# A graph layer's edge stage: a ring of twelve quads of gathered rows in place of eight, with the index copies put among the gathers

## What was changed

The ring holds twelve quads. GpSimd goes by groups of four quads, sixteen gathers. In the middle of a group, behind its eighth gather, it waits for the products of the next group's slots and copies the next group's sixteen index columns; at the start of a group it waits for the copy made there. VectorE's loop body, which goes once round the ring, becomes twelve quads, and the loop that has to run before the late pieces of `e4` are waited for has eight rounds in place of twelve, the same 96 quads.

```diff
 W = 32
 W8 = 8
 CHECKS = 8
-RING = 8
+RING = 12
+GROUP = 4
 ROUNDS = QUADS // RING
 REST = QUADS - ROUNDS * RING
 QE = QT * P
 CH = QE // 2
-E4_ROUNDS = 12
+E4_ROUNDS = 8
 E4_FIRST = E4_ROUNDS * RING * QT
 E4_PIECES = 8
 E4_PIECE = (TILES - E4_FIRST) // E4_PIECES
...
         def _(pool):
             miss = pool.value_load(m.misses[0:1, 0:1], min_val=0, max_val=CHECKS * P)
 
-            def pair(I, v, free):
-
-                q = I * RING + 2 * v
+            def copy_indices(I, v, quads, free):
+
                 if free:
-                    pool.wait_ge(prod_ready, q + 2 - RING)
-                    pool.sem_inc(prod_seen, 1)
-                nc.gpsimd.tensor_copy(idx[:, 2 * QT * v:2 * QT * v + 2 * QT], m.src[:, ds(q * QT, 2 * QT)]).then_inc(idx_ready, 1)
-                pool.wait_ge(idx_ready, RING // 2 * I + v + 1)
-                pool.sem_inc(prod_seen, 1)
-                for j in range(2 * QT * v, 2 * QT * v + 2 * QT):
+                    pool.wait_ge(prod_ready, I * RING + GROUP * v + quads - RING)
+                slots = slice(QT * GROUP * v, QT * (GROUP * v + quads))
+                nc.gpsimd.tensor_copy(idx[:, slots], m.src[:, ds((I * RING + GROUP * v) * QT, QT * quads)]).then_inc(idx_ready, 1)
+
+            def group(I, v, quads, following, free):
+
+                pool.wait_ge(idx_ready, RING // GROUP * I + v + 1)
+                pool.sem_inc(idx_seen, 1)
+                for j in range(QT * quads):
+                    slot = QT * GROUP * v + j
                     nc.gpsimd.indirect_dma_start(
-                        out=rows[:, j, :], out_offset=None, in_=m.h,
-                        in_offset=bass.IndirectOffsetOnAxis(ap=idx[:, j:j + 1], axis=0)).then_inc(rows_loaded[j // QT], 16)
+                        out=rows[:, slot, :], out_offset=None, in_=m.h,
+                        in_offset=bass.IndirectOffsetOnAxis(ap=idx[:, slot:slot + 1], axis=0)).then_inc(rows_loaded[slot // QT], 16)
+                    if following and j == QT * quads // 2 - 1:
+                        last = v == RING // GROUP - 1
+                        copy_indices(I + 1 if last else I, 0 if last else v + 1, following, free)
 
             with pool.If(miss == 0):
-                for v in range(RING // 2):
-                    pair(0, v, False)
-                with pool.Fori(1, ROUNDS) as I:
-                    for v in range(RING // 2):
-                        pair(I, v, True)
-                for v in range(REST // 2):
-                    pair(ROUNDS, v, True)
+                copy_indices(0, 0, GROUP, False)
+                for v in range(RING // GROUP):
+                    group(0, v, GROUP, GROUP, v == RING // GROUP - 1)
+                with pool.Fori(1, ROUNDS - 1) as I:
+                    for v in range(RING // GROUP):
+                        group(I, v, GROUP, GROUP, True)
+                for v in range(RING // GROUP):
+                    group(ROUNDS - 1, v, GROUP, GROUP if v < RING // GROUP - 1 else min(GROUP, REST), True)
+                for v in range(-(-REST // GROUP)):
+                    group(ROUNDS, v, min(GROUP, REST - GROUP * v), max(0, min(GROUP, REST - GROUP * (v + 1))), True)
             with pool.Else():
                 with pool.Fori(0, TILES) as t:
                     pool.wait_ge(g_idx, t + 1)
```

More of the change, by code:

```diff
@@ L438, in edge_block @@
         idx_ready = sem("idx_ready")
-        prod_seen = sem("prod_seen")
+        idx_seen = sem("idx_seen")
         loads_seen = sem("loads_seen")
```

## The program it belongs to

```python
hid = silu(edge_scalars @ fc_w1 * _inv(R))
w1, w2, w3, w4, w5 = jnp.split(hid @ fc_w2 * _inv(FC_HID), [64, 128, 160, 192], axis=-1)
es, ev = h_s[edge_src], h_v[edge_src]                 # the gather
m_s1 = w1 * es * e0
m_s2 = w4 * einsum('eci,ei->ec', ev, e1) * _inv(3)
m_v1 = (w2 * es)[:, :, None] * e1[:, None, :]
m_v2 = w3[:, :, None] * ev * e0[:, :, None]
m_v3 = w5[:, :, None] * cross(ev, e1[:, None, :]) * _inv(2)
agg_s = segment_sum(concat([m_s1, m_s2]), edge_dst) * inv_nn
agg_v = segment_sum(concat([m_v1, m_v2, m_v3], axis=1), edge_dst) * inv_nn
out = layernorm(x + gated(x @ sc + agg @ lin2))
```

## Baseline

| what | value |
|---|---|
| time, median of 3 (lowest, highest) | 6533.09 us (6499.48, 6541.71) |
| the profiled execution: its own time, its span | 6522.2 us, 6520.4 us |
| busy: PE, VectorE, ScalarE, GpSimd | 4776.0, 2584.3, 1731.5, 3072.4 us |
| idle of GpSimd before the index copy (L549, 391 copies) | 1761.2 us, of it 1618.4 us to a product (L491) |
| gathers (L553), 3128 of them | 2988.7 us busy, 955 ns each |
| mean granted TensorE clock | 0.856 |

### Profiler output for the unedited kernel

The page is one execution under the profiler, slowest core; times in us unless marked ns, Lnnn a source line. Parts: engine busy times, 40 slices in busy tenths (PEclk is TensorE's granted clock), DMA queues, the critical chain, the costliest instruction groups (busy, mean ns, idle before and its releaser), DMA issues. The chain is left out here.

```text
span 6520.4 us, 80511 instructions
## 1 busy us (share of the span) xinstructions
PE 4776.0 (73%) x17609; PEld 2060.3 (32%) x17609; DVE 2584.3 (40%) x7615; ACT 1731.5 (27%) x5088; POOL 3072.4 (47%) x3529
## 2 busy tenths in 40 slices
PE   8667777777777776677777767776767776777897
PEld 6222222222222222222222222222222222322575
DVE  2333333334333333333333333333433333433456
ACT  2222222222222222222222222222222222222221
POOL 0555545555555555455545545545555455555000
PEclk9888888888888888888888888888888888888998
DMA  5222222222222222222222222222222222222344
GB/s 180 69 72 72 74 69 73 72 73 76 70 73 71 70 71 71 68 70 70 71 69 72 71 68 75 74 70 70 74 71 74 69 73 72 72 72 71 99 130 128
DMA packets 431352, 506.88 MB, mean 78 GB/s; under 512 B 71411, under 2 KB 359568, under 8 KB 430948
## 3 DMA queue, kind: packets, MB, share of 16 engines
q0 software_dynamic: 150144, 256.45, 16.3%
q1 hardware_dynamic: 152658, 133.76, 7.0%
q10 hardware_dynamic: 128530, 116.45, 5.9%
HBM read 426.32 MB, written 80.06 MB: 78 GB/s over the span
## 5 line engine op out<-in xcount | busy, mean ns | idle before, releaser
L553 POOL DMA_INDIRECT rows<-h_table,idx x3128 | 2988.7, 955 | 1201.7 <-issue 967.5
L772 PE MATMUL psg<-tsum,shifts 128*128 128x448 f32 x1564 | 929.1, 682 | 1647.0 <-ACT tsum L605 892.1
L480 DVE TENSOR_TENSOR prod<-psw,rows 128x384 f32<-128x384 f32 (+2 forms) x3128 | 1211.8, 450 | 1586.0 <-PE psw L753 935.4
L600 ACT ACTIVATE aggsb<-psg 32x160 f32<-32x160 f32 x3128 | 923.3, 295 | 2784.9 <-remote 1338.4
L753 PE MATMUL psw<-fc,hid 128*128 128x480 f32 x3128 | 1391.7, 568 | 0.0
L772 PEld LDWEIGHTS psg<-tsum,shifts 128*128 128x128 f32 x1564 | 308.8, 220 | 2097.9 <-issue 1443.1
L549 POOL COPY idx<-src_cols 128x8 int32 (+1 forms) x391 | 82.5, 211 | 1761.2 <-DVE prod L491 1618.4
L774 PE MATMUL psg<-tsum,shifts 128*128 128x448 f32 x1562 | 912.2, 673 | 0.0
L762 PE MATMUL pst_e<-prod,sel 128*32 128x448 f32 x6256 | 890.9, 647 | 0.0
L605 ACT ACTIVATE tsum<-pst_e 128x448 f32<-128x448 f32 x782 | 425.5, 544 | 1220.2 <-remote 1075.5
L753 PEld LDWEIGHTS psw<-fc,hid 128*128 128x128 f32 x3128 | 606.2, 194 | 382.1 <-issue 334.1
(11 more groups left out here) (103 smaller groups left out, 1230.9 us busy)
## 6 DMA issues: line engine op xcount, KB each, us to landing
es<-in_esP ACTq DMA_DIRECT2D x782, 128.0 KB
agg_table<-aggsb SPq DMA_DIRECT2D x782, 80.0 KB
rows<-h_table,idx POOLq DMA_INDIRECT x3128
nag<-agg_table SPq DMA_DIRECT2D x24, 1280.0 KB, 6.1
h_table<-hrow ACTq DMA_DIRECT2D x24, 320.0 KB, 3.7
nxr<-in_x SPq DMA_DIRECT2D x24, 320.0 KB, 6.7
out<-y SPq DMA_DIRECT2D x24, 320.0 KB
e_cols<-in_e4T ACTq DMA_DIRECT2D x8, 686.0 KB
```

Source lines behind the costliest of these rows:

```text
L480: return nc.vector.tensor_tensor(out, w_part, ev, ALU.mult)
L553: nc.gpsimd.indirect_dma_start(out=rows[:, j, :], out_offset=None, in_=m.h, in_offset=bass.IndirectOffsetOnAxis(ap=idx[:, j:j + 1], axis=0 ...
L600: ins = nc.scalar.activation(aggsb[r, b, :], picked(psg[r, :], k), ACT.Copy)
L772: ins = nc.tensor.matmul(psg[:, 0:PW], shifts[:, b, 0, :, :], tsum[:, b, :], start=True, stop=not before)
```

## Measured

Run time went up by 11.6%.

| | before | after |
|---|---|---|
| time, median (lowest, highest), same chip | 6502.84 us (6472.49, 6550.39) | 7262.56 us (7257.41, 7276.26) |
| span of the profiled execution | 6520.4 us | 7264.7 us |
| busy: PE, VectorE, ScalarE, GpSimd | 4776.0, 2584.3, 1731.5, 3072.4 us | 4646.1, 2605.9, 1712.1, 3036.9 us |
| GpSimd idle before the index copies | 1761.2 us | 2707.3 us |
| mean granted TensorE clock | 0.856 | 0.813 |

The kernel is slower, by a ratio of 1.116 (95% interval 1.112 to 1.119), 760 us. No engine is busy for over 1% more; TensorE, ScalarE and GpSimd are busy for less. GpSimd stands idle 946 us longer before its copies, nearly all of it in waits for products.

A forecast was written before the change was run, and what follows sets the result against it. The prediction took the edge stage as bound by a cycle of gather burst, end of stop, product, next burst. Half of at most 320 us of hand-over was counted: 6533 - 160 = 6373, say 6375 us, between 6200 and 6640.

The forecast's parts named there:

- The edge stage is bound by a cycle: Edge stage: GpSimd waits for products, isn't short of time; burst, end of stop, product, next burst; 30.3 us per four quads.
- the stop: ScalarE and VectorE both standing still for about 10 us while gathers run, ending near the end of a burst.
- The hand-over between copy and gathers: GpSimd's 0.81 to 0.83 us between copy and first gather; removing it saves 1.64 us per four quads, 320 us at most.
- half of it comes back at the end: GpSimd's idle time can swallow savings, so half of the 320 us at most is counted: 160 us.
- six quads in hand: GpSimd's wait still lets it restart with six quads in hand; only the peak rises, from eight to ten.
- The strongest way to the other side: Bursts of at least sixteen gathers lengthen the consumers' stop: 32.2 us per four quads, 195 times, +370, about 6900 us.

## Looking back

### Why the prediction was wrong

The prediction said faster, 6375 us in a range of 6200 to 6640; the kernel took 7262.56 us, 11.6% more than before.

The main cause of the outcome: while GpSimd issues gathers in a row (one behind the other, 0.30 us apart), TensorE's signals reach the other engines late from the fifth gather on. An engine that waited for a step of TensorE went on a median of 0.28 us behind it where the step ended before a row's fifth gather, and 14.49 us behind it where it ended between the seventh and the eighth. So only about one quad gets through a row of gathers, whether it has eight or sixteen. The change turned rows of eight (9.78 us with 0.95 quads, and 5.45 us behind) into rows of sixteen (19.90 us with 1.01 quads, and 14.19 us for the other three). Four quads now take 34.1 us where they took 30.3; the difference, 3.8 us times 195 groups, is 740 us, and 760 were measured. The signals' lateness itself is read from the trace; that the length of the rows sets the time was tested by runs.

- "The edge stage is bound by a cycle: a burst, the end of the stop, a product, the next burst." Right. GpSimd was not short of time, and with plain loads by SyncE in place of the gathers the kernel took 0.671 of the time of before.
- "The hand-over between copy and gathers costs 1.64 us per four quads, and half of it comes back at the end." This step failed. The hand-over did go, but it was a break in the gathers, and without it TensorE's signals are held for longer. With one such break of 1.01 us put back into the changed kernel the ratio to the kernel before fell from 1.116 to 1.047; with one before every four gathers, and the copies and waits by single quads, it was 0.854, where single quads without the break gave 0.953. What was counted as a saving was the larger part of the loss. The profile of before spoke against the price: GpSimd stood idle for 1761.2 us before its copies, mostly in waits for products, so time saved on its side had nothing to shorten.
- "GpSimd restarts with six quads in hand as before, only the peak rises." The deeper ring did no harm and brought next to nothing: with the ring of twelve alone, and the gathers by pairs of quads as before, the kernel took 0.996 of the time of before. That the wait for four quads at a time costs nothing is not shown; see below.
- The strongest way to the other side, that the stop lengthens with the burst, to about 6900 us, named the right mechanism, but gave it too small a price, 370 us where 760 were measured. It took the price from two pairs of before that had joined (32.2 us for four quads), and those still had a break of 1 us in the middle, behind which most of a second quad went through: 76 such pairs in the profile of before had 1.67 quads in their sixteen gathers, where the sixteen without a break had 1.01. Without it the cycle was 34.1 us.

Of the excess of 0.116, the break in the middle gave back 0.069. The other 0.047 stays open: on a ring of twelve, rows of eight gathers took 1.047 of the time of before with a wait for four quads in the middle of the group, and 0.996 with a wait for two quads in front of each row. The size of the wait is the likely reason, but the two runs differ in the place of copy and wait too.

### What to carry to other kernels

Before an engine's pauses are squeezed out, ask what goes through while it pauses: if the others wait for signals whose senders finished long before, the pause is where the pipeline moves. In a trace, two engines that start within 0.1 us of each other after a "remote" wait may share one late signal: count which of the sender's steps each waited for, compare its end with the start of the waiting instruction, and count progress inside and behind the suspect's busy rows. Don't measure to the semaphore's next record, which can be a later one. Where gathers behave as here, issue them in short rows with a break: four gathers and 1 us, with the index copies and waits by single quads, took this kernel to 0.854 of its time.

### What the runs showed of the hardware

- While indirect gathers ran 0.30 us apart, signals of TensorE's steps came late from the fifth gather of a row on: the waiting instruction started a median of 14.49 us behind steps that ended between the seventh and the eighth gather, against 0.28 us for steps that ended before the fifth and 0.12 us for those behind the last. The signals of 134 of VectorE's products in the midst of such rows came at once (median 0.01 us). Rows of four gathers with a break of 1 us hindered less (2.01 us, and 0.81 quads in 4.84 us); rows of eight to sixteen let about one quad through. By what path gathers hold up a signal was not tried, nor is it known whether the results of the steps were in PSUM any earlier than their signals.
- A copy among the gathers (0.16 us of idle time before the next gather) was no break; a copy that GpSimd waits for (0.81 us) was.
- The Trainium skill, "SBUF — State Buffer", section "SBUF: two separate sides", has GpSimd contend only with VectorE, for a shared port, and says that TensorE never waits for anyone there. The trace shows no such contention: VectorE's products take 450 ns on average before, after, and without gathers. But something that TensorE sends does wait here, and the page has no case for it.
- TensorE's clock fell in the hold-up as well. TensorE's rows stop at 3046.25 us; its granted clock was 1.00 up to 3050 us, 0.50 (1.2 GHz) from 3052 to 3064 us and 0.98 to 1.00 (2.4 GHz) after that. The first pair of combining matmuls behind the stop took 1.86 us, the same pair before it 0.92 us.

```profile
3048.00:3050.00 2.00, 0.00 (x0) 0.00 (x0) 0.62 (x2) 0.00 (x0) 1.66 (x2) 1.00 0.33 78
...
3052.00:3054.00 2.00, 0.00 (x0) 0.00 (x0) 0.00 (x0) 0.00 (x0) 1.69 (x2) 0.50 0.32 81
...
3064.00:3066.00 2.00, 2.00 (x10) 1.26 (x7) 0.29 (x1) 0.93 (x2) 0.00 (x0) 0.98 0.08 20
```
